# Where the conv weights, the rank products and the folds of z are done in the prologue of a two-layer expert kernel

### What is the reference?

```
conv = x_m * conv_w[:, -1] + conv_b          # x_m = (xn @ w_up)[:, :I], I = 256
conv_act = conv * sigmoid(conv)
q, k = headwise(conv_act, q_w), headwise(conv_act, k_w)
v = headwise(x_m, v_w)
ig = concat([q, k, v]) @ ig_w + ig_b
...                                          # cell, norm over each head
hs = (hn + skip_w * conv_act) * silu(z)      # z = (xn @ w_up)[:, I:]
out += w_e * (x + hs @ w_down)               # for the two picked experts
```

### What does the change do?

The conv weight is no longer folded into WC through the transposed matrix `mT`, scaled into `mTs` and transposed back. GpSimd writes its product of `w_up` and the norm's weight straight into the record, two columns CW of the record hold the conv weights, and the loop's bias copy takes them as its scale. The rank products move from behind the second expert's key-query products to a place before them. VectorE's folds of z for experts 4 to 7 move to ScalarE.

```diff
-REC = IB + NH
+CW = IB + NH
+REC = CW + CH
...
@@ SyncE, before the first copy of a record
-            sp.wait_ge(s_par2, 4)
+            sp.wait_ge(s_par2, 5)
             sp.wait_ge(s_kq, 2 * E)
-            sp.wait_ge(s_wc, E)
+            sp.wait_ge(s_wl, E)
             sp.wait_ge(s_wz, E)
@@ GpSimd, fold(e)
-                g.tensor_scalar(wraw[:, e, 0:I], wraw[:, e, 0:I], w, None, ALU.mult).then_inc(s_wl, 1)
+                g.tensor_scalar(rec[:, e, WC:WC + I], wraw[:, e, 0:I], w, None, ALU.mult).then_inc(s_wl, 1)
@@ ScalarE
+            a.activation(rec[:, :, CW:CW + CH], qkvT[:, 3 * r:4 * r, 3].rearrange("p (e c) -> p e c", c=CH), ACT.Copy).then_inc(s_par2, 1)
...
-                a.activation(mT[:, p].rearrange("p c t -> p (c t)"), bank[0][:, 0:I], ACT.Copy)
-                for c in range(CH):
-                    at = 3 * r + e * CH + c
-                    a.activation(mTs[:, p, c, :], bank[0][:, c * P:(c + 1) * P], ACT.Copy,
-                                 scale=qkvT[:, at, 3:4]).then_inc(s_mT, 1)
+                a.activation(mT[:, p].rearrange("p c t -> p (c t)"), bank[0][:, 0:I], ACT.Copy).then_inc(s_mT, 1)
...
             def prepare2(e):
-                act.wait_ge(s_pWc, e + 1)
-                a.activation(rec[:, e, WC:WC + I], bank[3][:, 0:I], ACT.Copy).then_inc(s_wc, 1)
...
+            def fold_z(e):
+                if e % 2 == 0:
+                    act.wait_ge(s_wraw[e // 2], 16)
+                at = 3 * r + e
+                a.activation(rec[:, e, WZ:WZ + I], wraw[:, e, I:2 * I], ACT.Copy, scale=parT[:, at:at + 1]).then_inc(s_wz, 1)
 
             for e in range(E):
                 prepare1(e)
                 if e:
                     prepare2(e - 1)
+                if 1 <= e <= E // 2:
+                    fold_z(e + E // 2 - 1)
...
                         a.activation(pre[:, b, c, 0:halves(j) * P], PC[:, c * TS:c * TS + halves(j) * P], ACT.Identity,
-                                     bias=rbuf[:, r, CB + c:CB + c + 1]).then_inc(s_pre, 1)
+                                     bias=rbuf[:, r, CB + c:CB + c + 1], scale=rbuf[:, r, CW + c:CW + c + 1]).then_inc(s_pre, 1)
@@ TensorE
-            def prepare1(e):
+            def prepare1(e, between=None):
...
-                    ins = t.transpose(bank[0][:, c * P:(c + 1) * P], wraw[:, e, c * P:(c + 1) * P], ident[:])
+                    ins = t.transpose(bank[0][:, c * P:(c + 1) * P], rec[:, e, WC + c * P:WC + (c + 1) * P], ident[:])
...
                 ins.then_inc(s_pV, 1)
+                if between:
+                    between()
                 if e:
                     pe.wait_ge(s_kq, 2 * e)
...
             def prepare2(e):
-                pe.wait_ge(s_mT, 2 * e + 2)
-                if e:
-                    pe.wait_ge(s_wc, e)
-                for c in range(CH):
-                    ins = t.transpose(bank[3][:, c * P:(c + 1) * P], mTs[:, p, c, :], ident[:])
-                ins.then_inc(s_pWc, 1)
+                pe.wait_ge(s_mT, e + 1)
                 pe.wait_ge(s_vT, e + 1)
...
             prepare1(0)
-            prepare1(1)
-            route_rank(0)
+            prepare1(1, lambda: route_rank(0))
             prepare2(0)
@@ VectorE, route(0), after the picks
-                for e in range(E // 2, E):
-                    fold_z(e)
                 dve.wait_ge(s_rank[l], 1)
```

More of the change, by code:

```diff
@@ L201, in program @@
         mT = sb("mT", [P, 2, CH, P])
-        mTs = sb("mTs", [P, 2, CH, P])
         vT = sb("vT", [P, 2, CH, P + NH])
@@ L288, in program @@
         s_wz = sem("wz_ready")
-        s_pT, s_pV, s_pKQ, s_pWc, s_pWv = (sem(n) for n in ("mT_psum", "vT_psum", "kq_psum", "wc_psum", "wv_psum"))
-        s_mT, s_vT, s_kq, s_wc, s_rec = (sem(n) for n in ("mT_copied", "vT_copied", "kq_copied", "wc_copied", "record_ready"))
+        s_pT, s_pV, s_pKQ, s_pWv = (sem(n) for n in ("mT_psum", "vT_psum", "kq_psum", "wv_psum"))
+        s_mT, s_vT, s_kq, s_rec = (sem(n) for n in ("mT_copied", "vT_copied", "kq_copied", "record_ready"))
         s_par2 = sem("params_in_record")
@@ L999, in _ @@
             one_out = bank[4][:, 0:P]
-            def prepare1(e):
+            def prepare1(e, between=None):
                 pe.wait_ge(s_wl, e + 1)
                 if e:
-                    pe.wait_ge(s_mT, 2 * e)
+                    pe.wait_ge(s_mT, e)
                 for c in range(CH):
-                    ins = t.transpose(bank[0][:, c * P:(c + 1) * P], wraw[:, e, c * P:(c + 1) * P], ident[:])
+                    ins = t.transpose(bank[0][:, c * P:(c + 1) * P], rec[:, e, WC + c * P:WC + (c + 1) * P], ident[:])
                 ins.then_inc(s_pT, 1)
@@ L1491, in _ @@
             spread_blocks()
[L1493 to L1498, removed]
             dve.wait_ge(s_const, 1)
```

### Where does the old version spend its time?

How to read it: one execution, slowest core, us unless ns; L and a number is a source line. 1 busy time by engine, 2 the same in 40 slices (tenths; PEclk the granted TensorE clock), 3 DMA queues, 4 the chain that set the end, 5 groups by cost and what they waited for, 6 DMA issues and landing times.

```text
span 335.1 us, 7118 instructions
## 1 busy us (share of the span) xinstructions
PE 310.3 (93%) x1949; PEld 247.7 (74%) x1949; DVE 225.6 (67%) x880; ACT 184.2 (55%) x524; POOL 214.0 (64%) x252
## 2 busy tenths in 40 slices
PE   8999986899999999999897888998999999999973
PEld 3799965789999999998786874856656576666632
DVE  4998942688888888888888962989945532223206
ACT  2937764677767765666466622664222348666500
POOL 7899974448888888877787451447773035565620
PEclk9969999999999999999999999999999999999999
DMA  7970319024887785633444305101111212222135
GB/s 204 341 244 1 127 32 331 13 103 148 307 312 284 262 304 172 231 120 115 173 143 179 121 18 200 67 0 51 53 58 41 64 41 80 73 87 73 48 113 225
DMA packets 27382, 46.57 MB, mean 139 GB/s; under 512 B 4304, under 2 KB 15376, under 8 KB 27216
## 3 DMA queue, kind: packets, MB, share of 16 engines
q1 hardware_dynamic: 17360, 28.45, 24.1%
q0 software_dynamic: 4256, 8.74, 8.1%
q10 hardware_dynamic: 5728, 8.93, 7.5%
HBM read 15.90 MB, written 14.87 MB: 92 GB/s over the span
## 4 chain that ended last, share of the span: by engine, by line
PE 49%; POOL 17%; DVE 12%; issue 10%; DMA 7%; ACT 3%; SPq 1%; POOLq 0%; DVEq 0%; ACTq 0%
PE psum L1099 13%; POOL xslots L680 7%; POOL yrows L686 5%; PE psum L1262 4%; PE psum L1128 4%; PE psum L1118 4%; PE psum L1156 4%; PE psum L1122 4%; DMA blocks<-yrows 3%; PE psum L1145 2%; POOL rh L655 2%; PE psum L1281 2%; PE psum L945 2%; PE psum L997 1%; DVE x L1591 1%
## 5 line engine op out<-in xcount | busy, mean ns | idle before, releaser
L686 POOL DMA_INDIRECT yrows<-yx,sid x31 | 29.6, 956 | 36.3 <-ACT yx L911 34.0
L655 POOL TENSOR_TENSOR rh<-c2ve,neghalf 128x8 f32<-128x8 f32 (+1 forms) x23 | 35.7, 1552 | 21.5 <-DVE c2ve L1571 21.4
L630 POOL DMA_INDIRECT xg<-xrows,gidx x39 | 38.6, 989 | 12.5 <-issue 11.0
L641 POOL DMA_INDIRECT yrows<-yx,sidx x39 | 39.4, 1009 | 10.6 <-issue 9.0
L1099 PE MATMUL psum<-yx,blocks 128*128 128x256 f32 (+1 forms) x184 | 43.2, 358 | 1.6 <-DMA blocks<-rec 1.6
L815 ACT ACTIVATE x1T<-psum 128x512 f32<-128x512 f32 (+1 forms) x23 | 12.2, 533 | 44.3 <-DVE iq L1535 44.3
L1619 DVE TENSOR_TENSOR x1T<-psum,xn 128x256 f32<-128x256 f32 x31 | 13.2, 425 | 33.2 <-ACT xn L905 33.1
L1099 PEld LDWEIGHTS psum<-yx,blocks 128*128 128x128 f32 x184 | 29.4, 192 | 3.4 <-issue 1.8
L1262 PE MATMUL psum<-rec,yx 128*128 x62 | 31.9, 597 | 0.0
L1187 PE MATMUL psum<-x1T,rec 128*128 128x512 f32 x64 | 29.5, 596 | 0.0
L1099 PE MATMUL psum<-wraw,blocks 128*128 128x256 f32 (+1 forms) x92 | 21.5, 356 | 5.8 <-DVE wraw L1580 5.8
(11 more groups left out here) (268 smaller groups left out, 832.1 us busy)
## 6 DMA issues: line engine op xcount, KB each, us to landing
blocks<-rec SPq DMA_DIRECT2D x23, 523.0 KB, 4.0
xslots<-frow ACTq DMA_DIRECT2D x6, 1032.0 KB, 4.6
blocks<-yrows SPq DMA_DIRECT2D x7, 512.0 KB, 5.5
blocks<-wd SPq DMA_DIRECT2D x23, 128.0 KB, 3.8
wraw<-in_L_attn_w_up SPq DMA_DIRECT2D x4, 512.0 KB, 6.0
blocks<-xslots SPq DMA_DIRECT2D x31, 64.5 KB, 1.8
x<-in_L_attn_hidden_states SPq DMA_DIRECT2D x4, 256.0 KB, 5.1
rec<-in_L_ffn_w_gate SPq DMA_DIRECT2D x1, 1024.0 KB, 11.2
```

The costliest lines, as they stand in the source:

```text
L630: g.indirect_dma_start(xg[:, b, h, :], None, xrows, bass.IndirectOffsetOnAxis(ap=gidx[0][:, unit(j) + h:unit(j) + h + 1], axis=0)).then_in ...
L641: g.indirect_dma_start(yrows[0], bass.IndirectOffsetOnAxis(ap=sidx[0][:, unit(j) + h:unit(j) + h + 1], axis=0), yx[:, (j + 2) % RY, 0, h * ...
L655: g.tensor_tensor(rh[:, 0:n], c2ve[:, 0:n], neghalf[:, 0:n * NH].rearrange("p (h k) -> p h k", h=n), ALU.pow).then_inc(s_rh, 1)
L686: g.indirect_dma_start(yrows[1], bass.IndirectOffsetOnAxis(ap=sid[:, j:j + 1], axis=0), yb2[:, j % R2Y, :], None).then_inc(s_scat2[j % R2Y ...
```

### How fast was the old version?

| | before |
|---|---|
| time, median of 3 | 337.28 us |
| profiled execution, its own time | 337.38 us |
| its span | 335.1 us |
| TensorE products busy | 310.3 us (93%) |
| VectorE busy | 225.6 us (67%) |
| ScalarE busy | 184.2 us (55%) |
| GpSimd busy | 214.0 us (64%) |
| chain that ended last | PE 49%, POOL 17%, DVE 12%, issue 10%, DMA 7%, ACT 3% |

### What happened to the run time?

Slower: a run takes 0.87% more time than it did.

| | before | after |
|---|---|---|
| time, first comparison | 337.33 us (12 executions, 336.69 to 341.51) | 345.89 us (12 executions, 339.57 to 358.76) |
| ratio of the times, without those named below | | 1.0087, 95% interval 1.0046 to 1.0127 |
| profiled execution, its own time | 337.38 us | 350.33 us |
| its span | 335.1 us | 348.3 us |
| TensorE products busy | 310.3 us | 320.2 us |

The kernel became slower by 0.9% by the ratio. The ratio leaves out the executions that lie over 1.5% above their kernel's fastest; of the changed kernel these are half, among them the profiled one, so the median of all moved by much more (8.6 us) and the two traces are compared here stage by stage. Against the changed kernel's fastest execution the loss is 2.9 us (339.57 less 336.69).

A forecast was written before the change was run, and what follows sets the result against it. The prologue's end was taken as set by a chain across engines, the later loop as bound by TensorE. Earlier rank products (0.6) and the last expert's shorter chain (0.4) took 337.3 us to 336.3, range 335.0 to 337.6.

The forecast's parts named there:

- gain of 1.0 us: Before the first tile of the first expert loop: 0.6 plus 0.4 us, carried through to the end; faster by over 0.2%: 0.62.
- the scale on the loop's bias copy: Inside the loop: the scale rides on a bias copy issued anyway, so nothing was counted for it.
- The earlier rank products: Prologue: rank products start about 0.9 us earlier, of which 0.4 to 0.8, say 0.6 us, reaches the one-hot products.
- GpSimd's eight one-hots: Prologue: made until 42.29, they become the limit on how much of the earlier rank products' 0.9 us arrives.
- GpSimd's own queue: Prologue: GpSimd's work ahead of its one-hots was taken as unchanged by the change.
- The shorter tail of the last expert: Prologue end: WC's copy (0.28) and second transposes (0.41) leave the chain before the weight load; counted 0.4 us, part being covered.
- the way to the slower side: TensorE waits more between one-hot products, clock falls to 1.2 GHz, last expert's products double: 338.6 us, net cost 1.3; slower: 0.11.

### Why was the prediction wrong?

The forecast was a gain of 1.0 us, to 336.3 us; the ratio of 1.0087 is a loss.

**The main cause of the measured slowdown of 0.9% is the scale on the loop's bias copy.** The prediction counted nothing for it, as it "rides on a bias copy that is issued anyway", and held the loop to be bound by TensorE. This is the step that failed. The copy of 256 columns takes 560 ns instead of 471, two stand in a row, and they are links of a ring that closes once in each tile: convolution products, two bias copies, tanh, VectorE's gate, products with the gated result, the products behind them on TensorE, and again. TensorE, busy without a break by the page, was ahead of that ring by only some 0.03 us a tile, an estimate from the 0.18 us that the ring gained and the 0.15 us that TensorE lost. With 0.18 us more the ring rules, and a large tile takes 6.95 us instead of 6.81. Over the loop this is 2.5 to 2.9 us: it took 155.3 us in the kernel before, 157.9 in the changed one, 157.8 when a scale of ones was the only thing added to the kernel before (whose time rose by 0.68%, interval 0.29 to 1.06%), and 155.2 when only the scale was left out of the changed kernel (ratio to before 0.9987, interval 0.9937 to 1.0037), though its record still had the eight bytes more. The measured ratio of the change is 1.0087, or 2.9 us. That ratio leaves out half of the changed kernel's executions. By the medians of all executions the loss is 8.6 us, and the scale is the smaller part of it: added alone it cost 2.8 us, and the changed kernel without it still lost 4.7 us, with the clock low in its prologue in the profiled execution (below).

The Trainium skill, ScalarE: Activation LUTs, What ACT_TABLE_LOAD costs, states that each operand which points to a column of 128 values adds about 93 ns to an activation; these traces agree with 89 ns. The trace of before held the warning too: a copy of 128 columns with scale and bias took 484 ns in the normalisation, one with the bias alone 356 in the loop. Not all of that difference is the scale, as the loop's copy with both took 445 ns after the change.

**The earlier rank products, counted at 0.6 us, gave 0.3: the mechanism was right, the size was not.** The forecast named GpSimd's eight one-hots as the limit behind VectorE. With the rank products moved alone, they were the limit: GpSimd finished at 42.24, TensorE waited 0.76 us for it, and the first record was copied 0.3 us earlier than before. That is half of the term, and that kernel had 2.4 GHz all through where the one before spent 7 us at 1.2 GHz. The trace of before allowed no more: there GpSimd finished at 42.29, and four products behind it, 0.39 us together, would end at 42.68 by estimate, against 42.98. GpSimd's own queue did not stay as it was, either: two folds of z took 3.92 us instead of 1.82, and they ran beside VectorE's two long products of 1.6 us, the first of which started ahead of them. The Trainium skill, GPSIMD Engine Reference, Specifications, says that GpSimd shares its way to SBUF with VectorE; this trace agrees, with its 3.92 against 1.82 us.

**The shorter tail of the last expert, 0.4 us: measured 0.2.** From the end of the one-hot products to the first copy of a record the kernel before took 5.45 us (42.98 to 48.43), the one with the new preparation but the old place of the rank products 5.28 to 5.29. The copy and the transposes of WC did leave the chain, but the product for WV of the expert before took most of their place on it.

**The gain of 1.0 us as a whole** was therefore at most some tenths, except where the clock happened to stay high. With rank products in their old place, no scale, and a clock as before (low from 16 to 23 us), the first record was copied at 48.6, not before 48.4, and 12 executions gave a ratio of 1.001 (0.9967 to 1.0053). With 2.4 GHz all through the prologue and the scale kept, it was copied at 47.3; the kernel before was not profiled at such a clock, so what of this 1.1 us is the preparation and what the clock stays open.

**The clock was named as the way to the slower side, in the wrong place and too small.** The prediction put a fall behind the one-hot products, at a cost of 2.3 us. In the changed kernel's profiled execution it fell 1 us behind TensorE's wait for the picks, at about 25 us, lasted 27 us and made the prologue 10.4 us longer. This is a second loss beside the main one. The changed kernel's other executions fit it: the six that took over 345 us had a mean granted clock of 0.922 to 0.963, the other six 0.969 to 0.988. Without the scale, the changed kernel took over 343 us in 6 of 10 executions, the kernel before in 3 of 53. With the rank products put back too it was 1 of 12, with two idle transposes for each expert put back instead 0 of 12; and in the one profile of the latter the clock fell behind such a wait but rose again at 28.6 us instead of 52.5. The slowest executions, over 10 us above their kernel's own fastest, came only with both halves of the new prologue: 4 of 12 of the changed kernel and 4 of 10 of the changed kernel without the scale, but none of 95 of all others, though these reach 9.5 us and the limit of 10 us was chosen after the counting.

So the runs suggest that both the wait and the lighter work of an expert are needed for the slowest executions. That isn't shown: the two kernels with a half put back ran on another chip, where neither slow kernel ran, and the one profile of the changed kernel without the scale (343.18 us) has its clock low from 11 to 35 us, ahead of the place of the wait. Nor does a wait make the clock fall each time, or a fall need one: with the rank products moved alone a wait of 1.7 us passed without a fall; in the kernel before the clock fell at 16.3 us, behind three microseconds in which TensorE was busy all the time; and with a scale of ones added to that kernel it was low from 11 to 35 us. The Trainium skill, TensorE: Matmul & The Clock Gate, What's actually happening, says that the number of slow products differs from run to run; the runs here agree: of 23 executions of the kernel before on one chip, the fastest (336.24 us) had a mean granted clock of 0.997, the slowest (345.74 us) one of 0.954. What in TensorE's work makes the clock rise again stays open.

### What carries over to other kernels?

An engine that the page shows as busy all of the time isn't proof of slack elsewhere: add up the ring of dependencies that closes once in each turn of the loop, and if it comes to the engine's own pace, what is added to it costs nearly its full length (0.18 us more in the ring, 0.15 us a tile here). An operand that replaces a preparation once for each expert is paid in each tile, here 46 times 89 ns, of which 2.6 us reached the end of the loop, against some tenths of a microsecond. In a prologue, a stretch at the lower clock can cost more than the whole change was to gain (10.4 us against 1.0 in one execution), and one execution doesn't show how often it comes.

### What did the runs show of the hardware?

- A column of scales on an activation costs 89 ns (471 to 560 ns at 256 columns, 356 to 445 at 128).
- TensorE stayed at 1.2 GHz for 27 us in which it was busy without a break with products of 4 to 132 columns and transposes of 128; with two more transposes for each expert it went back to 2.4 GHz after some 3 us in the execution that was profiled.
- A wait of 1.5 to 1.7 us at 2.4 GHz was followed by a fall of the clock in two profiled executions and by none in a third.
- In the kernel before the clock fell at 16.3 us although TensorE was busy from 13 to 16 us without a break.
- GpSimd's multiplication of 128 by 256 numbers took 0.9 us alone and, in one profile, 2.0 us on average beside VectorE's products of 1.6 us.
